# Convolution, recurrence and two norms on one core: a new head, factors kept in PSUM, and transfers by image tile

## The chip, the core and the metric

The kernel runs on one core of a Trainium2 chip. The metric is the device time of one execution in microseconds (us); lower is better. The core's engines are TensorE (PE, and PEld for its weight loads), VectorE (DVE), ScalarE (ACT), GpSimd (POOL) and SyncE (SP), which here issues the DMAs.

## What is computed

The input x is 256 images of 64 channels by 32x32 pixels (64 MB in float32). The images are 4 sequences of 64 steps. Cut to what matters:

```python
# layer 0: group norm, 3x3 convolution to 192 channels, then a gated recurrence over the 64 steps
y = conv3x3(_gn(x), conv_w) + conv_b                     # (4, 64, 3*64, 32, 32)
f_gate, i_gate, h_tilde = split(y, 3)
# h_t = f * h_(t-1) + (1 - f) * g(h_tilde), written with log_sigmoid, cumsum and cumlogsumexp
x = x + h
# layer 1: group norm, then a masked batch norm over the whole batch
v = _gn(x);  m = (v.sum(axis=1) != 0)                    # a mask of each image's pixels
var = variance of v over all unmasked pixels, padded to the fullest image's count
x = x + where(m, v / sqrt(var + EPS), v)
```

The variance needs every image, so the output can only be written after the whole batch has been through layer 0.

## The kernel before

**Tiles.** A group is one time step of the four sequences, 1 MB. It lies as two tiles of 128 partitions x 1024 pixels; a tile holds two images, one in partitions 0 to 63 and one in 64 to 127. `GROUPS` is 64, and a loop body treats four groups.

**First part (to about 1550 us).** For each group SP loads the raw images into `X` (two transfers of 64 partitions x 2 tiles, function `images_of`) and once more one of the two tiles, with its halves exchanged, into `XA`. DVE takes group-norm statistics (`statistics`, `finish`), POOL raises them to the power -0.5 (`rstd`), ACT normalises into `XN` and rounds to `XH` (float16), POOL computes the remainder `XL`. PE convolves in `unit`: three passes of 9 taps (high weight x `XH`, high x `XL`, low x `XH`), each tap as four matmuls of 64x64 on the array's four quadrants. ACT takes the gates from PSUM to `F`, `S`, `Tc`, DVE runs the recurrence on `H` and POOL adds it to `X`. With a lag of one to three groups the second norm makes `Y`, PE sums its channels (`channel_sums`), DVE turns the sums into a mask `MK`, SP stores the mask and loads it back spread over the channels (`MB`), and DVE (`masked`) and ACT (`squares`) collect the sums.

**The head.** `X`, `XA`, the table with the identity and the weights `w_v` are all issued by SP, in this order. DVE first runs `step(-2)`, the statistics of group 0, then prepares the weights (difference, largest magnitude, scale, split into high and low). PE transposes them (36 matmuls), and DVE copies them to `wst`. The starting state `H` comes in four transfers of 64 partitions.

**What stays on the chip.** The groups' sums x + h go to `x1_dram`, but the last `RESIDENT` = 12 stay in `X`. At the end of the first part the first `EARLY` = 9 groups are fetched back into buffers that have fallen free (`early_group`, `fetch_early`), so the second part starts with `KEPT` = 21 groups in SBUF.

**Between the parts.** `last_half` and `finish` close the recurrence and the statistics of group 63. The masks of groups 62 and 63 are left: 62 is stored, loaded back into `MB` and then used by `masked`; 63 is spread by PE from `MK` into PSUM. Then counts, the fold over channels and the power follow, and `first_fixed` lets PE start the second part.

**Second part.** For each group `p` and tile `k`, PE spreads the stored mask `MA` into one of three PSUM tiles (`spread_again`), ACT turns it into a factor in `F` or `S` (`gain`), DVE multiplies (`scale`), and the mean is added by DVE for tile 0 and by ACT for tile 1 (`add_mean`). `put(p)` waits for both tiles and issues two stores of 64 partitions x 2 tiles; from the fourth group on `fetch_x1` follows, which refills a buffer once its store has landed. All of SP's DMAs go through one queue in program order.

## Time and profile before

| | |
|---|---|
| median of three runs | 1871.22 us (1871.03 to 1874.05) |
| profiled execution, its own time | 1871.17 us |
| its span, first to last instruction | 1869.4 us |
| busy: PE, DVE, ACT, POOL | 1675.2, 1635.1, 1202.0, 815.4 us |
| HBM read, written | 191.20 MB, 122.16 MB |

The profiled execution is one of the kernel's usual ones; 1.8 us of its time lie outside the span. Times in the rows are counted from the span's start. A row of the timeline merges neighbouring instructions of one line; what ended the idle time of the engine before it stands in brackets. Shares of busy time are means over parts with different limits, so the stretches have to be looked at one by one.

### The profile page before, as it was taken

The numbers are of one execution on the slowest core, as the hardware profiler recorded it, in microseconds if no ns is written. First come the engines' busy times: TensorE is split into PE (matmuls) and PEld (weight loads), VectorE is DVE, ScalarE is ACT, GpSimd is POOL, SyncE is SP. The second block draws the span as 40 slices with busy tenths as digits, with TensorE's granted clock in tenths as the row PEclk, the third lists the DMA queues.
The fourth block names the chain that finished last, engine by engine and source line by source line (L and its number), as shares of the span: only waits on it lengthen the run. The fifth ranks groups of instructions, "written<-read, shape, count | busy, mean of one in ns | idle before, by whom it ended". The sixth has DMA issues, their size and how long they took to land.

```text
span 1869.4 us, 65782 instructions
## 1 busy us (share of the span) xinstructions
PE 1675.2 (90%) x28465; PEld 858.3 (46%) x28465; DVE 1635.1 (87%) x2763; ACT 1202.0 (64%) x1221; POOL 815.4 (44%) x533
## 2 busy tenths in 40 slices
PE   5999999999999999999999999999999995666430
PEld 3655555555555555555555555565555552000000
DVE  5799999999999999999999999999999988999660
ACT  4566666666666666666666666666666654999760
POOL 4555555555555555555555555555454552000000
PEclk9999999999999999999999999999999997555555
DMA  8355555554545444444545555455433306999999
GB/s 177 93 138 137 138 137 137 130 130 120 137 136 137 133 130 133 132 129 132 137 137 137 137 137 137 137 133 130 106 88 83 88 18 224 345 423 424 423 420 384
DMA packets 99863, 317.25 MB, mean 170 GB/s; under 512 B 11105, under 2 KB 44769, under 8 KB 86305
## 3 DMA queue, kind: packets, MB, share of 16 engines
q1 hardware_dynamic: 99616, 313.41, 55.7%
q8 instruction: 223, 3.65, 0.9%
q14 instruction: 24, 0.19, 0.0%
HBM read 191.20 MB, written 122.16 MB: 168 GB/s over the span
## 4 chain that ended last, share of the span: by engine, by line
PE 82%; DMA 10%; ACT 3%; DVE 2%; issue 1%; SPq 0%; ACTq 0%; DVEq 0%
PE conv L497 78%; PE sums L509 3%; DMA out_dram<-X 2%; DMA out_dram<-XN 1%; DMA out_dram<-XA 1%; DMA out_dram<-MB 1%; DMA out_dram<-H 1%; DMA H<-x_dram 1%; DMA X<-x_dram 1%; DMA XN<-x_dram 1%; ACT F L695 1%; ACT S L695 1%; ACT X L703 1%; DMA XA<-in_x 0%; DMA mask_dram<-MK 0%
## 5 line engine op out<-in xcount | busy, mean ns | idle before, releaser
L497 PE MATMUL conv<-XH,wst 64*64 64x496 f16 (+3 forms) x18432 | 1037.0, 373 | 2.5 <-DVE wst L963 2.5
L497 PEld LDWEIGHTS conv<-XH,wst 64*64 64x64 f16 x18432 | 552.2, 107 | 464.7 <-issue 53.9
L735 POOL TENSOR_TENSOR X<-X,H 128x1024 f32<-128x1024 f32 x127 | 357.7, 2816 | 655.0 <-DVE H L885 655.0
L497 PE MATMUL conv<-XL,wst 64*64 64x496 f16 (+3 forms) x9216 | 536.2, 372 | 0.4 <-issue 0.4
L497 PEld LDWEIGHTS conv<-XL,wst 64*64 64x64 f16 x9216 | 278.8, 107 | 213.1 <-issue 3.9
L627 ACT ACTIVATE S<-conv,both 128x1024 f32<-128x1024 f32 x127 | 153.0, 1204 | 291.3 <-PE conv L497 290.5
L610 ACT ACTIVATE F<-conv,both 128x1024 f32<-128x1024 f32 x128 | 154.3, 1205 | 262.4 <-PE conv L497 262.4
L906 DVE SCALAR_TENSOR_TENSOR Y<-MB,Y 128x1024 f32<-128x1024 f16 x126 | 281.1, 2267 | 1.5 <-DMA MB<-mask_dram 1.5
L726 POOL TENSOR_TENSOR XL<-XN,XH 128x1024 f16<-128x1024 f32 x128 | 270.9, 2140 | 6.9 <-ACT XH L602 6.9
L575 PE MATMUL conv<-MA,wst 32*128 32x512 f16 x256 | 131.1, 616 | 100.7 <-ACT F L695 48.2
L880 DVE TENSOR_TENSOR Tc<-Tc,S 128x1024 f32<-128x1024 f32 x127 | 155.6, 1225 | 56.3 <-ACT Tc L628 55.9
L789 DVE BATCH_NORM_STATS2 bn<-X 128x6 f32<-128x512 f32 x254 | 161.9, 679 | 2.3 <-POOL X L735 2.3
L882 DVE SCALAR_TENSOR_TENSOR S<-F,Tc 128x1024 f32<-128x1024 f32 x127 | 156.8, 1235 | 4.4
L885 DVE TENSOR_TENSOR H<-F,S 128x1024 f32<-128x1024 f32 x127 | 155.9, 1228 | 4.4
L883 DVE TENSOR_TENSOR F<-F,H 128x1024 f32<-128x1024 f32 x127 | 154.4, 1215 | 0.0
L638 ACT ACTIVATE Y<-X,norm 128x1024 f32<-128x1024 f32 x127 | 150.0, 1229 | 5.6 <-POOL norm L750 5.5
L628 ACT ACTIVATE Tc<-conv,both 128x1024 f32<-128x1024 f32 x127 | 152.0, 1197 | 0.0
L647 ACT ACTIVATE Y<-Y 128x1024 f32<-128x1024 f32 x128 | 133.7, 1050 | 4.1 <-DVE Y L906 4.1
L602 ACT ACTIVATE XH<-XN 128x1024 f16<-128x1024 f32 x128 | 127.8, 1051 | 0.0
L742 POOL TENSOR_TENSOR pw<-ve,power 128x4 f32<-128x4 f32 x67 | 83.7, 1249 | 87.9 <-DVE ve L869 87.9
L575 PEld LDWEIGHTS conv<-MA,wst 32*128 32x128 f16 x256 | 16.6, 106 | 214.3 <-ACT F L695 105.6
L593 ACT ACTIVATE XN<-X,norm 128x1024 f32<-128x1024 f32 x64 | 78.6, 1229 | 17.8 <-POOL norm L750 17.8
(146 smaller groups left out, 1239.3 us busy)
## 6 DMA issues: line engine op xcount, KB each, us to landing
X<-in_x SPq DMA_DIRECT2D x128, 512.0 KB, 6.4
x_dram<-X SPq DMA_DIRECT2D x52, 1024.0 KB, 5.9
out_dram<-X SPq DMA_DIRECT2D x72, 512.0 KB, 15.8
XA<-in_x SPq DMA_DIRECT2D x128, 256.0 KB, 7.4
MB<-mask_dram SPq DMA_DIRECT2D x126, 256.0 KB, 4.1
X<-x_dram SPq DMA_DIRECT2D x24, 1024.0 KB, 17.3
Y<-x_dram SPq DMA_DIRECT2D x6, 1024.0 KB, 17.3
out_dram<-Y SPq DMA_DIRECT2D x12, 512.0 KB, 15.8
```

The source lines that it names most:

```text
L497: last = mm(to, wst[rows_of(from_half), TAPS * wpart + tap, outs], source, start=(n == 0), stop=(n == len(PASSES) - 1))
L610: nc.scalar.activation(pixels(F, h), halves(conv[:, bank_pair(0, h), :]), ACT.Sigmoid, bias=both[:, 0, 1:2], scale=both[:, 0, 0:1]).then_i ...
L627: nc.scalar.activation(pixels(S, h), pair, ACT.Sigmoid, bias=both[:, 1, 1:2], scale=both[:, 1, 0:1])
L628: nc.scalar.activation(pixels(Tc, h), pair, ACT.Identity, bias=both[:, 1, 2:3], scale=both[:, 1, 0:1]).then_inc(s["hid_done"], 1)
L726: nc.gpsimd.tensor_tensor(tile_of(XL, g, k), XN[:, k, :], tile_of(XH, g, k), ALU.subtract)\
L735: nc.gpsimd.tensor_tensor(at, at, pixels(H, h), ALU.add).then_inc(s["x1_ready"], 1)
L789: last = v.bn_stats(bn2[:, k, 6 * h:6 * h + 6], x_tile(g, k)[:, h * HALF:(h + 1) * HALF])
L880: v.tensor_tensor(c, c, i, ALU.max).then_inc(s["g_ready"], 1)
L882: v.scalar_tensor_tensor(i, f, 1.0, c, ALU.subtract, ALU.mult)
L883: v.tensor_tensor(f, f, state, ALU.mult).then_inc(s["fh_ready"], 1)
L885: v.tensor_tensor(state, f, i, ALU.subtract).then_inc(s["h_ready"], 1)
L906: v.scalar_tensor_tensor(at, spread_mask, 1.0, at, ALU.mult, ALU.mult, accum_out=keep_of(g, K_S1 + k, 1)).then_inc(s["ym_ready"], 1)
```

## The change

1. **Head.** The first tile of `X` and both halves of `XA` are loaded first; the second tile follows after the table and has its own semaphore (`second_tile_in`), for which only POOL waits. The weights are issued by ACT, on its own queue. DVE does the first four instructions of the weights ahead of the statistics of group 0, the rest behind them. PE runs 8 extra matmuls of 128x512 between the transposes and the wait for `wst`; their result isn't used.
2. **Transfers by image tile.** `X`, `H` and the output move one tile of 128 partitions x 1024 pixels at a time. On the HBM side the access is 2 sequences x 64 channels x 1024 pixels. The images of tile 1 and of `XA` change places for that. `put` stores tile 0 as soon as it is ready, then tile 1.
3. **Last masks.** The masks of both last groups are spread by PE (`spread_last`); the store of mask 62 and four fetches move in SP's order.
4. **Factors in PSUM, 23 kept groups.** ACT writes the factor over the mask in one of four PSUM tiles (`factors`), DVE reads it there, and `F` and `S` are free for two more early groups (`EARLY` = 11). PE waits for DVE (`t_done`) before it overwrites a tile, where it waited for ACT (`gain_ready`).

```diff
-FIRST, EARLY = 6, 9
+FIRST, EARLY = 6, 11
...
+    x_q = x.rearrange("(k e t) c h w -> t k e c (h w)", k=TILES, e=2)
+    out_q = out.rearrange("(k e t) c h w -> t k e c (h w)", k=TILES, e=2)
+    h0_v = h0.rearrange("(k e) c h w -> k (e c) (h w)", k=TILES)
...
-        conv = ctx.enter_context(nc.psum_tensor("conv", [128, 3, PX], f32))
-        sums = ctx.enter_context(nc.psum_tensor("sums", [128, HALF], f32))
-        stat = ctx.enter_context(nc.psum_tensor("stat", [128, HALF], f32))
+        conv = ctx.enter_context(nc.psum_tensor("conv", [128, 4, PX], f32))
+        sums, stat = conv[:, 3, 0:HALF], conv[:, 3, HALF:PX]
...
+        def factors(n):
+
+            return conv[:, n % 4, :]
...
+                for k in range(TILES):
+                    sp.dma_start(X[:, slot + k, :], sequences_of(x_q, g, k)).then_inc(loaded[g.slot(XRING)], 16)
                 for half in range(2):
-                    sp.dma_start(X[rows_of(half), slot:slot + TILES, :], images_of(x_v, g, half))\
-                        .then_inc(loaded[g.slot(XRING)], 16)
-                for half in range(2):
-                    sp.dma_start(XA[rows_of(half), g.slot(2), :], step_of(x_v[2 + half], g))\
+                    sp.dma_start(XA[rows_of(half), g.slot(2), :], step_of(x_v[3 - half], g))\
                         .then_inc(loaded[g.slot(XRING)], 16)
...
+            sp.wait_ge(s["ym_ready"], NT - 2 * TILES)
+            fetch_early(4)
             sp.wait_ge(s["conv_done"], 2 * NT)
...
+            store_mask(last_group + -1)
             for n in range(2, 4):
                 fetch_early(n)
-            step(At(None, GROUPS))
             sp.wait_ge(s["x1_ready"], NT)
-            for n in range(4, 6):
+            for n in range(5, 9):
                 fetch_early(n)
...
             def put(p):
-                sp.wait_ge(s["out0_ready"], p + 1)
-                sp.wait_ge(s["out1_ready"], p + 1)
-                for image in range(2):
-                    sp.dma_start(images_of(out_v, At(None, group_at(p)), image),
-                                 x1_flat(p)[rows_of(image)].rearrange("c (k x) -> c k x", k=TILES))\
-                        .then_inc(out_stored[p % KEPT], 16)
+                for k in range(TILES):
+                    sp.wait_ge(s[f"out{k}_ready"], p + 1)
+                    sp.dma_start(out_q[group_at(p), k], x1_tile(p, k)).then_inc(out_stored[p % KEPT], 16)
...
+            for n in range(8):
+                mm(conv[:, 2, 0:HALF], ident16[:, :], split[:, 0:HALF], start=True, stop=True)
             pe.wait_ge(s["weights_laid"], 1)
...
-                    wait(pe, s["gain_ready"], n - 2)
+                    wait(pe, s["t_done"], n - 3)
                     for h in range(2):
-                        last = mm(conv[:, n % 3, h * HALF:(h + 1) * HALF], spread[rows, place, 2 * k + h, :],
+                        last = mm(factors(n)[:, h * HALF:(h + 1) * HALF], spread[rows, place, 2 * k + h, :],
...
-                    nc.scalar.activation(gains(p)[:, k, :], conv[:, n % 3, :], ACT.Identity,
+                    nc.scalar.activation(factors(n), factors(n), ACT.Identity,
```

Three places show how the order moves. First SP's queue at the very start (names are destination<-source; `small` is the bias). Before:

```order
L357 DMA X<-in_x 64x2x1024 x2
L360 DMA XA<-in_x 64x1024 x2
L398 DMA X<-in_table 128x128
L399 DMA X<-in_L_conv_conv_w 64x576
L400 DMA X<-in_L_conv_conv_w 64x576
L401 DMA X<-in_L_conv_conv_w 64x576
```

And of the change, at the same place:

```order
L393 DMA X<-in_x 128x1x1024
L395 DMA XA<-in_x 64x1024 x2
L396 DMA X<-in_table 128x128
L397 DMA X<-in_x 128x1x1024
L398 DMA small<-in_L_conv_conv_b 64x1
```

What the statistics wait for is 1 MB instead of 1.5 MB of this queue, and the three weight transfers now stand on ACT's queue.

Then SP's queue between the parts (`x_dram` is `x1_dram`). Before, from the first early fetch on:

```order
L422 DMA XN<-x_dram 128x2048
L422 DMA XA<-x_dram 128x2048
L435 DMA wst<-in_spread 128x2176
L422 DMA XH<-x_dram 128x2048
L422 DMA XL<-x_dram 128x2048
L374 DMA mask_dram<-MK 8x512
L384 DMA MB<-mask_dram 64x4x512 x2
L422 DMA Tc<-x_dram 128x2048
L422 DMA H<-x_dram 128x2048
L374 DMA mask_dram<-MK 8x512
L446 DMA MA<-mask_dram 128x512
L422 DMA MB<-x_dram 128x2048
```

And of the change, where the same two fetches of `XN` and `XA` stand just ahead of the first row:

```order
L417 DMA MB<-x_dram 128x2048
L432 DMA wst<-in_spread 128x2176
L372 DMA mask_dram<-MK 8x512
L417 DMA XH<-x_dram 128x2048
L417 DMA XL<-x_dram 128x2048
L417 DMA Tc<-x_dram 128x2048
L417 DMA H<-x_dram 128x2048
L417 DMA F<-x_dram 128x2048
L417 DMA S<-x_dram 128x2048
L372 DMA mask_dram<-MK 8x512
L443 DMA MA<-mask_dram 128x512
L417 DMA Y<-x_dram 128x2048 x2
```

The two loads of the spread mask are gone, one fetch stands ahead of the table `wst`, and after the first mask's store six fetches in a row stand ahead of the last mask's store and of `MA`.

Last PE's rows between the parts (`conv<-MK` is a mask spread into PSUM, `conv<-Y` the channel sums, which lie in `conv`'s fourth tile). Before:

```order
L509 MATMUL sums<-Y,staying 32x512 x8
L556 MATMUL conv<-MK,wst 128x512 x4
L561 MATMUL stat<-count,counting 128x64 x7
L565 MATMUL sums<-end,staying 128x2
L575 MATMUL conv<-MA,wst 128x512 x256
```

And of the change:

```order
L501 MATMUL conv<-Y,staying 32x512 x4
L542 MATMUL conv<-MK,wst 128x512 x4
L501 MATMUL conv<-Y,staying 32x512 x4
L542 MATMUL conv<-MK,wst 128x512 x4
L559 MATMUL conv<-count,counting 128x64 x7
L563 MATMUL conv<-end,staying 128x2
L573 MATMUL conv<-MA,wst 128x512 x256
```

PE has one more group of four matmuls, ahead of the channel sums of group 63.

## Rows read from the trace of the kernel before

**Rows 1.** Busy time by stretch: us, each engine (instructions), PEclk, DMA share, GB/s.
```profile
2.00:24.00 22.00, 2.80 (x40) 2.38 (x44) 10.72 (x47) 4.49 (x6) 5.80 (x6) 1.00 1.03 217
24.00:1549.00 1525.00, 1524.60 (x27923) 831.44 (x27918) 1392.72 (x2449) 971.02 (x1001) 801.34 (x509) 1.00 0.48 125
...
1592.00:1610.00 18.00, 11.43 (x23) 1.51 (x24) 17.98 (x19) 18.00 (x18) 0.00 (x0) 0.50 0.89 265
1640.00:1820.00 180.00, 93.67 (x182) 11.50 (x182) 143.38 (x138) 152.44 (x140) 0.00 (x0) 0.50 1.02 423
1850.00:1860.00 10.00, 0.00 (x0) 0.00 (x0) 0.00 (x0) 0.00 (x0) 0.00 (x0) 0.50 1.03 415
```

**Rows 2.** Timeline of the head: start, us, engine, line, operation.
```profile
10.68 0.69 DVE L801 BATCH_NORM_STATS2 bn<-X 128x6 f32<-128x512 f32 x1 [9.76 <-DMA XA<-in_x]
...
14.38 0.16 DVE L869 SCALAR_TENSOR_TENSOR ve<-dm,pv 128x4 f32<-128x4 f32 x1
...
14.59 0.74 DVE L946 TENSOR_TENSOR X<-X 64x576 f32<-64x576 f32 x1
...
16.53 0.15 DVE L951 TENSOR_SCALAR own<-small 128x1 f32<-128x1 f32 x1
...
18.65 2.38 PE L539 MATMUL conv<-ident,Tc 128*64 128x128 f16 x36 [18.65 <-DVE Tc L956]
...
20.25 4.22 POOL L726 TENSOR_TENSOR XL<-XN,XH 128x1024 f16<-128x1024 f32 x2 [3.43 <-ACT XH L602]
21.07 2.45 DVE L963 COPY wst<-conv 128x128 f16<-128x128 f16 x18 [2.16 <-PE conv L539]
...
23.58 3.97 PE L497 MATMUL conv<-XH,wst 64*64 64x512 f16 x36 [2.54 <-DVE wst L963]
...
24.98 2.00 ACT L671 ACTIVATE S<-H 128x1024 f32<-128x1024 f32 x2 [3.86 <-DMA H<-in_L_conv_h]
...
27.34 2.42 PE L497 MATMUL conv<-XL,wst 64*64 64x512 f16 x36
...
29.59 3.98 PE L497 MATMUL conv<-XH,wst 64*64 64x512 f16 x72
...
34.33 1.19 ACT L610 ACTIVATE F<-conv,both 128x1024 f32<-128x1024 f32 x1
...
37.43 1.20 ACT L627 ACTIVATE S<-conv,both 128x1024 f32<-128x1024 f32 x1 [1.92 <-PE conv L497]
```

**Rows 3.** Timeline between the parts, the same columns.
```profile
1572.69 1.94 PE L509 MATMUL sums<-Y,staying 128*32 128x512 f32 x8 [10.67 <-ACT Y L638]
...
1574.38 1.23 DVE L906 SCALAR_TENSOR_TENSOR Y<-MB,Y 128x1024 f32<-128x1024 f16 x1 [1.48 <-DMA MB<-mask_dram]
...
1575.80 0.69 DVE L893 TENSOR_SCALAR_CACHE_REDUCE MK<-sums 128x512 f16<-128x512 f32 x1
...
1577.80 1.22 DVE L906 SCALAR_TENSOR_TENSOR Y<-conv,Y 128x1024 f32<-128x1024 f32 x1
...
1581.23 0.33 SPq L446 DMA_DIRECT2D MA<-mask_dram  x1
```

**Rows 4.** Busy time by stretch between the parts, columns as in rows 1.
```profile
1566.00:1568.00 2.00, 0.00 (x0) 0.00 (x0) 1.97 (x4) 0.00 (x0) 0.00 (x0) 0.50 1.04 438
...
1594.00:1596.00 2.00, 0.90 (x3) 0.12 (x2) 2.00 (x3) 2.00 (x3) 0.00 (x0) 0.50 0.96 215
```

**Rows 5.** Timeline of the second part's start.
```profile
1590.33 1.15 ACT L703 ACTIVATE XN<-XN,kept 128x1024 f32<-128x1024 f32 x1
...
1591.56 1.32 SPq L461 DMA_DIRECT2D out_dram<-XN  x2
```

**Rows 6.** Timeline in the second part, where it isn't short of data.
```profile
1612.00 2.12 PE L575 MATMUL conv<-MA,wst 32*128 32x512 f16 x4 [1.10 <-ACT F L695]
...
1615.23 2.12 PE L575 MATMUL conv<-MA,wst 32*128 32x512 f16 x4 [1.10 <-ACT S L695]
```

More of the change, by code:

```diff
@@ L393, in step @@
                 load(g + 3)
-            load(At(None, 0))
-            taps = CH * TAPS
-            sp.dma_start(once, table[:, 0:C_STAY]).then_inc(s["weights_in"], 16)
-            sp.dma_start(X[0:CH, WT, 0:taps], w_v[0:CH, :]).then_inc(s["weights_in"], 16)
-            sp.dma_start(X[0:CH, WT + 1, 0:taps], w_v[CH:2 * CH, :]).then_inc(s["weights_in"], 16)
-            sp.dma_start(X[CH:128, WT, 0:taps], w_v[2 * CH:3 * CH, :]).then_inc(s["weights_in"], 16)
+            sp.dma_start(X[:, 0, :], x_q[0, 0]).then_inc(loaded[0], 16)
+            for half in range(2):
+                sp.dma_start(XA[rows_of(half), 0, :], x_v[3 - half, 0]).then_inc(loaded[0], 16)
+            sp.dma_start(once, table[:, 0:C_STAY]).then_inc(s["ident_in"], 16)
+            sp.dma_start(X[:, 1, :], x_q[0, 1]).then_inc(s["second_tile_in"], 16)
             sp.dma_start(small[0:CH, 0:1], b_v[0]).then_inc(s["bias_in"], 16)
@@ L405, in _ @@
             load(At(None, 1))
-            for seq in range(SEQS):
-                half, k = ((0, 0), (1, 0), (1, 1), (0, 1))[seq]
-                sp.dma_start(H[rows_of(half), k, :], h0_v[seq]).then_inc(s["h0_in"], 16)
+            for k in range(TILES):
+                sp.dma_start(H[:, k, :], h0_v[k]).then_inc(s["h0_in"], 16)
             sp.dma_start(staying[:, :], table[:, C_STAY:]).then_inc(s["consts_in"], 16)
@@ L541, in _, with spread_last @@
             last.then_inc(s["transposed"], 1)
+            for n in range(8):
+                mm(conv[:, 2, 0:HALF], ident16[:, :], split[:, 0:HALF], start=True, stop=True)
             pe.wait_ge(s["weights_laid"], 1)
-            for n in range(GROUPS + 2):
+            def spread_last(g, banks):
+                pe.wait_ge(s["mask_ready"], g.value(1, 1))
+                for k in range(TILES):
+                    for h in range(2):
+                        rows = slice(64 * k + 32 * h, 64 * k + 32 * h + 32)
+                        last = mm(conv[:, banks[k], h * HALF:(h + 1) * HALF], wst[rows, BLOCKS, :],
+                                  MK[rows, g.slot(2), :], start=True, stop=True)
+                    last.then_inc(s["last_spread"], 1)
+            for n in range(GROUPS + 1):
                 if n == TILES:
@@ L551, in _ @@
             pe.wait_ge(s["hid_done"], NT + 1)
-            pe.wait_ge(s["mask_ready"], GROUPS)
-            for k in range(TILES):
-                for h in range(2):
-                    rows = slice(64 * k + 32 * h, 64 * k + 32 * h + 32)
-                    last = mm(conv[:, k, h * HALF:(h + 1) * HALF], wst[rows, BLOCKS, :],
-                              MK[rows, last_group.slot(2), :], start=True, stop=True)
-                last.then_inc(s["last_spread"], 1)
+            spread_last(last_group + -1, (0, 1))
+            channel_sums(last_group)
+            pe.wait_ge(s["ym_ready"], NT - TILES - 1)
+            spread_last(last_group, (2, 0))
             pe.wait_ge(s["counts_ready"], 1)
@@ L733, in add_h @@
                 wait(pool, s["h_ready"], g.value(2, h + 1))
+                if g.i is None and g.plus == 0:
+                    pool.wait_ge(s["second_tile_in"], 16)
                 at = x_pixels(g, h)
@@ L797, in statistics @@
                 if fresh.exists():
-                    dve.wait_ge(loaded[fresh.slot(XRING)], fresh.round(XRING, 64, 64))
+                    short = 16 if fresh.slot(XRING) == 0 else 0
+                    dve.wait_ge(loaded[fresh.slot(XRING)], fresh.round(XRING, 64, 64 - short))
                     for k in range(TILES):
```

48 lines of the change are left out of this document (23 added, 25 removed).

## The prediction

> **What bounds the kernel now.** I read the busy times of a few stretches first. The reader should see two parts there. In the first part PE is busy for 1524.60 of 1525 us, and the DMA engines for 0.48 of the time; in the second they are busy for 1.02 and move 423 GB/s [rows 1]. So the first part can only be shortened where PE doesn't work yet, in its first 24 us; the second is bytes divided by a rate. The timeline of the head comes next. The reader is to see two chains that meet at the convolution: the statistics of group 0 begin when `XA` has landed (10.68 us), lead to `ve` (14.38) and end in `XL` (20.25 + 4.22 = 24.47 us); the weights, behind the statistics on DVE, lead to the transposes at 18.65 and to `wst` at 23.52, and the convolution starts at 23.58 [rows 2]. Then the timeline between the parts, where a mask that makes a round trip through HBM holds DVE up for 1.48 us [rows 3], and the start of the second part, where the DMA engines are 0.89 busy but move only 265 GB/s in 18 us [rows 1].
>
> **A rate that matters twice.** The same busy DMA engines move 217 GB/s in the head and 215 GB/s at the first stores, but 438 GB/s during the early fetches and 415 GB/s with many stores outstanding [rows 1, 4]. The first two move one transfer of 64 partitions after another, the fetches use 128 partitions; but they also have rows twice as long, so the trace doesn't say which counts. The stores at 415 GB/s have the same shape as those at 215, so short rows alone aren't the reason. I take the width of a transfer as the likelier one. The Trainium skill (SBUF — State Buffer, section Door 1, the DMA port swizzle) says that 64 adjacent partitions reach only half of the ports, which fits the 217 against 438 GB/s; by it a one-tile load of 0.52 MB would take 1.2 us, by the rate of the head's row 2.4 us.
>
> **The head.** The statistics wait for 1.05 MB instead of 1.57 MB, with 0.44 MB of weights beside them on ACT's queue. Before, 1.57 MB at 217 GB/s are 7.2 us, so 3.4 of the 10.68 us are issue and landing. Now: all 1.49 MB at 217 give 6.9 us, a start at 10.3; all at 438 give 3.4 us, a start at 6.8. With the `X` tile at 438 (1.2 us) and the rest, partly in different halves, in about 3.8 us I take 8.5, a gain of 2.2. The four weight instructions ahead of it (14.59 to 16.53, 1.94 us [rows 2]) fit before that if the weights land by 6.5; if they came last, they would delay the statistics by up to 1.9 us.
> - `ve` at 12.2, `XL` complete at 24.47 - 2.2 = 22.3.
> - Weights: `L951` to the transposes took 2.1 us, the cast of the identity 0.2; so transposes at 14.6, done at 17.0, `wst` laid at 19.5.
> - The 8 extra matmuls. The first 36 matmuls of the convolution took 3.97 us, later 72 took 3.98 [rows 2]: four run side by side, so nine steps of 512 columns cost 0.44 us each at first and 0.22 later, the lower and the upper of TensorE's two levels, though the column of the granted clock says 1.00 throughout. PE had been idle for 2.54 us. Eight steps at 0.44 take 3.5 us and end at 20.5; if the upper level comes in meanwhile, at 19.5. The first pass then costs 2.0 us and ends at 21.5 to 22.5, about when `XL` is there. If the clock stays low it ends at 24.4.
> - So the second pass starts at 22.4 instead of 27.34, and its own slow start (2.42 us where 36 matmuls later take 2.0) goes too: 5.3 us.
> - What is late next: PE's third unit needs `F`, which was ready at 35.5, while the second unit ended at 37.4 [rows 2]. Now PE wants it at about 32.1. `F` stands on ACT behind `XN` and `XH` of group 1, these behind the statistics of group 1, which follow the copies to `wst` (4.0 us earlier): 31.5. `H`, for which ACT waited until 24.98, lands near 18 by the same rates and is covered. A margin of 0.6 us; I take 5.2 for the head, with 3.0 (the narrow rate, or a slow clock) and 6.5 as bounds. PE then never waits in the first part, so this gain stays.
>
> **In the loop** nothing changes on PE; loads come in other shapes, with the DMA half idle: 0, as long as a tile lands in less than a group's 24 us.
>
> **The last masks.** `masked` of group 62 starts at once instead of at 74.38 (plus 1500, as in all that follows). It was ready at 72.9, so 1.48 us are free. But the mask of group 63 needs the sums, 72.69 + 1.94 = 74.63, while it ran at 75.80 behind `masked` [rows 3]: now 74.75. Gain 1.0. The mask from PSUM costs 1.22 us as from SBUF (1.23) [rows 3]. The extra four matmuls run while PE waits for the sums. Bounds 0 and 1.5.
>
> Six fetches now stand ahead of the last mask's store. The last four are issued near 67.6; with two before them, 6.3 MB at 438 GB/s from about 64 end at 79, so the 8 KB land near 80.5 and `MA` near 83 (it was issued at 81.23 [rows 3]). DVE wants it only after its first group, near 89. Nothing, but up to 2 us if those fetches ran at 215. The other two fetches (2.1 MB, 4.9 us) follow by 88 and are through before the first store.
>
> **The second part.** It begins 1.0 us after the shift above. Tile 0 can be stored when DVE has it, which is when ACT starts with tile 1 (90.33), not at 91.56 [rows 5]: 1.2 us. Two groups less are fetched in it, 2.1 MB at 423 GB/s: 4.9 us; the fetches themselves lie in DMA time that was idle. Then its start: 18 us at 265 GB/s lack 6.7 us of work at 423. Now computing sets the pace, one group in 3.23 us [rows 6], 325 GB/s, for the 11 us until refills join in; that lacks 2.6 us, and about 1 us goes for the first landing. I take 3.0 saved, between 0 (the width doesn't matter) and 4.1. The factors in PSUM add no wait: PE, ACT and DVE take 1.2, 1.2 and 1.3 us for a tile, 3.7 us for a round, for which four PSUM tiles allow 6.5. ACT writes over what it reads, which no row shows; I take the same time as to SBUF. If it were 0.1 us slower, only the 11 us would notice.
>
> **Sum.** 5.2 + 1.0 + 1.2 + 4.9 + 3.0 = 15.3 us. The span of 1869.4 becomes 1854.1, the time 1855.9 with the 1.8 us outside it. The profiled execution (1871.17) and the median (1871.22) are the same, so this compares with the median directly.
>
> **Rivals.**
> - *A, as above*: 1850 to 1860 us. Chance 0.5.
> - *B, the width of a transfer doesn't set its rate.* For it: only the mean over many transfers is seen, and the fetches differ in row length too. Against it: 215 and 415 GB/s for the same stores. Then the statistics start 0.4 us earlier only, `XL` ends at 24.1, the head gives 3.3, the start of the second part 0: 10.4 in all, 1861 us. Chance 0.2.
> - *C, slower: a tile's transfer is spread over a few of the 16 DMA engines only.* The mechanism: the tile's HBM side counts 2 sequences first, then 64 channels, where each transfer before counted 64 or 128 rows first. If an engine's share is cut along that first count, two engines do the work. Price: 423 GB/s over 16 are 26.4 GB/s each; half a tile takes 9.9 us on its engine. 128 stores are 1270 us, the refills' share on the same engines another 100, against 278 us now: 1090 more. In the loop two tiles take 19.8 us a group, and the rest of the 0.48 x 24 us some 6.6: 26.4 us against 24, so the loads become the bound there and cost about 150. In all near 3100 us. It decides as soon as fewer than about 13 engines serve a store (67 MB at 26.4 GB/s each beside 100 us of refills). For it speaks no row, since no transfer of the kernel before has such a first count; against it none either. Chance 0.17. The Trainium skill (DMA: Bandwidth & Descriptors, the section on why a DMA increments its semaphore by 16) states that the number of engines is the largest up to 16 that divides the slowest count of both sides, which is 2 here; no row of this trace can show it.
> - *D, a new wait eats most of the gain*: `F` late in the head, or `MA` late between the parts (2 us), or a slow PSUM factor. 1862 to 1868 us. Chance 0.08.
> - *E*, the rest: 0.05, half of it slower or no change.
>
> **The numbers.** The likeliest is A, 1856 us. A, B, D and half of E lie between 1846 and 1868; C is left out with 0.17. A's own range is 1850 to 1860. A measurement tells 0.2% (3.7 us) from no change. Faster: A, B, D and half of E, 0.80. Same 0.02. Slower: C and the rest, 0.18.
>
> **What would show it.** The first statistics at 8.5 and not 10.3 (A against B), with 400 GB/s or more in single slices of the head; the second pass near 22.4, with 72 matmuls in 4.0 us from the first; the first store 7.4 us earlier (near 1584) and 325 GB/s behind it; PE without gaps from there to 1545; 41 refills. C would show at once: the first statistics after 12 us, DMA busy at 0.1 while `X` lands, landings of 10 us for half a megabyte, and a second part of over 1000 us. The forecast is wrong if a store's landing grows, if PE waits for `F` in the head, or if the rate of the second part isn't 423 GB/s any more.

## The result, and the profile after

| | before | changed kernel |
|---|---|---|
| time, median (runs) | 1871.12 us (4) | 3745.97 us (4) |
| span of the profiled execution | 1869.4 us | 3745.3 us |
| ratio to before | | 2.001, 95% interval 1.998 to 2.004 |
| DMA engines busy, groups' loop | 0.48 | 0.26 |
| one group of the loop | 24.0 us | 37.3 us |
| from the channel sums of group 62, PE's last work before it waits between the parts, to the end | 308.5 us | 1406.4 us |

The change doubles the time. Rival C of the prediction came about. The busy times by stretch, in the columns of [rows 1], are those of the head, the loop, one stretch in which nothing but `X` lands, the second part, and its last stores:

```profile
2.00:24.00 22.00, 0.00 (x0) 0.00 (x0) 7.51 (x25) 1.49 (x2) 1.93 (x3) 1.00 0.32 87
...
24.00:1000.00 976.00, 682.20 (x11452) 329.41 (x11456) 525.45 (x993) 395.85 (x404) 345.93 (x211) 0.84 0.26 85
...
990.00:1000.00 10.00, 10.00 (x196) 5.32 (x188) 0.00 (x0) 3.15 (x3) 0.17 (x1) 1.00 0.13 51
...
2370.00:3700.00 1330.00, 124.17 (x242) 15.16 (x240) 194.24 (x187) 202.86 (x186) 0.00 (x0) 0.50 0.21 81
...
3700.00:3745.00 45.00, 0.00 (x0) 0.00 (x0) 0.00 (x0) 0.00 (x0) 0.00 (x0) 0.50 0.12 51
```

The reader should look at the last two columns first. No engine computes in the last 45 us, only stores are in flight, and yet the DMA engines are busy for 0.12 of the time, where before they were at 1.03 [rows 1]. 0.12 of 16 engines is two engines; they move 51 GB/s, 26 each, and 415 GB/s over 16 is 26 each as well. The engines work at their old pace, but two of them work. PE now waits for three tenths of the loop, and its granted clock falls to 0.84 on average.

The timeline of one group of the loop, on SP, DVE and ACT (start, us, engine, line, operation), shows how that reaches PE:

```profile
1012.14 1.35 SPq L356 DMA_DIRECT2D X<-in_x  x2
1013.68 8.45 SPq L358 DMA_DIRECT2D XA<-in_x  x2
1022.49 0.68 SPq L372 DMA_DIRECT2D mask_dram<-MK  x1
1038.05 1.48 SPq L382 DMA_DIRECT2D MB<-mask_dram  x2
1039.85 0.36 SPq L366 DMA_DIRECT2D x_dram<-X  x1
1049.46 1.35 SPq L356 DMA_DIRECT2D X<-in_x  x2
```
```profile
1037.78 0.69 DVE L804 BATCH_NORM_STATS2 bn<-X 128x6 f32<-128x512 f32 x1 [15.32 <-DMA XA<-in_x]
...
1046.70 2.37 ACT L636 ACTIVATE Y<-X,norm 128x1024 f32<-128x1024 f32 x2 [12.58 <-POOL norm L752]
...
1049.13 1.93 PE L501 MATMUL conv<-Y,staying 128*32 128x512 f32 x8 [10.55 <-ACT Y L636]
1050.99 3.97 PE L489 MATMUL conv<-XH,wst 64*64 64x512 f16 x36
```

From the issue of `X` at 1012.14 the statistics wait until 1037.78, 25.6 us. From there it is 11.7 us over `ve`, `norm` and `Y` to the next issue of `X` at 1049.46. The load into the ring waits for `y_ready` of the group that frees the buffer, and that group's `norm` comes out of the same `finish` as that of the group just landed, so it waits for the landing too. 25.6 + 11.7 = 37.3 us is the group's time. The last eight groups go to buffers of their own, and their loads don't wait for `y_ready`: in the same trace `X` is then issued some 28.3 us apart (2051.91, 2079.96, 2108.28, 2136.88). No store of `x1` stands in SP's queue in this stretch either, so it alone doesn't prove the chain. The first 36 matmuls behind the wait take 3.97 us and not about 2.0: the wait costs the upper of TensorE's two levels as well.

The head, the answer to [rows 2], is late in all its steps, since the weights and `XA` share the engines with the tiles:

```profile
10.61 0.75 DVE L946 TENSOR_TENSOR X<-X 64x576 f32<-64x576 f32 x1 [9.69 <-DMA X<-in_L_conv_conv_w]
...
17.98 0.69 DVE L804 BATCH_NORM_STATS2 bn<-X 128x6 f32<-128x512 f32 x1 [5.45 <-DMA XA<-in_x]
...
32.54 3.98 PE L489 MATMUL conv<-XH,wst 64*64 64x512 f16 x36 [3.72 <-DVE wst L966]
...
36.30 2.83 PE L489 MATMUL conv<-XL,wst 64*64 64x512 f16 x36
```

The second pass starts at 36.30 and not 27.34, 9.0 us late. Between the parts, beside [rows 3], all is as hoped: from the sums of group 62 to the first factors it takes 22.75 us where it took 23.86.

```profile
2338.86 1.06 PE L501 MATMUL conv<-Y,staying 128*32 128x512 f32 x8
...
2361.61 4.73 PE L573 MATMUL conv<-MA,wst 32*128 32x512 f16 x10 [1.54 <-DVE MA L1030]
```

So the ledger of the 1876 us is: 9 in the head, 769 in the loop (the sums of group 62 come 778 us late), -1 between the parts, and 1099 in the second part. In that part SP's queue shows each store at the pace of two engines; these rows take the place of [rows 5], in a stretch with refills:

```profile
2895.65 10.15 SPq L450 DMA_DIRECT2D Y<-x_dram  x1
2905.85 11.17 SPq L455 DMA_DIRECT2D out_dram<-XH  x2
2917.07 4.86 SPq L450 DMA_DIRECT2D Y<-x_dram  x1
2921.97 18.94 SPq L455 DMA_DIRECT2D out_dram<-XL  x2
```

A group's two stores are 1.05 MB, 2.5 us at 423 GB/s. They hold SP's queue for 11 and 19 us; my reading is that it can hand on no more than two engines work off.

### The profile page after: what moved, and what is told of

It is laid out like the page before. It is cut to its first block, busy times and chain, and to the rows that moved or that the text cites. A ratio compares the mean times of both kernels' runs of the same rounds, so it can differ in the third digit from the quotient of the medians.

```text
span 3745.3 us, 65582 instructions
## 1 busy us (share of the span) xinstructions
PE 1802.9 (48%) x28477; PEld 825.5 (22%) x28477; DVE 1565.8 (42%) x2763; ACT 1205.2 (32%) x1221; POOL 862.1 (23%) x533
## 4 chain that ended last, share of the span: by engine, by line
issue 32%; SPq 22%; POOL 13%; DMA 10%; DVE 5%; ACT 4%; PE 3%; POOLq 0%; ACTq 0%; DVEq 0%
SPq L455 11%; SPq L450 9%; DMA XA<-in_x 6%; POOL XL L726 6%; POOL X L737 3%; DMA X<-x_dram 3%; POOL pw L744 3%; SPq L358 2%; PE conv L489 2%; ACT conv L695 1%; POOL norm L750 1%; ACT Y L636 1%; DVE H L888 1%; DVE Tc L883 1%; DVE S L885 1%
## 5 line engine op out<-in xcount | busy, mean ns | idle before, releaser
L489 PE MATMUL conv<-XH,wst 64*64 64x496 f16 (+3 forms) x18432 | 1103.1, 391 | 27.1 <-ACT F L608 23.3
L489 PEld LDWEIGHTS conv<-XH,wst 64*64 64x64 f16 x18432 | 532.2, 112 | 619.2 <-issue 172.2
L501 PE MATMUL conv<-Y,staying 128*32 128x512 f32 x512 | 118.5, 1016 | 629.2 <-ACT Y L636 629.2
L804 DVE BATCH_NORM_STATS2 bn<-X 128x6 f32<-128x512 f32 x64 | 44.4, 694 | 901.4 <-DMA XA<-in_x 901.4
L744 POOL TENSOR_TENSOR pw<-ve,power 128x4 f32<-128x4 f32 x67 | 129.9, 1939 | 926.9 <-DVE ve L872 926.9
L489 PEld LDWEIGHTS conv<-XL,wst 64*64 64x64 f16 x9216 | 259.7, 108 | 237.3 <-issue 12.0
L1043 DVE SCALAR_TENSOR_TENSOR X<-X,kept,conv 128x1024 f32<-128x1024 f32 x72 | 89.0, 1277 | 461.9 <-DMA X<-x_dram 460.9
L703 ACT ACTIVATE X<-X,kept 128x1024 f32<-128x1024 f32 x36 | 42.8, 1190 | 458.9 <-DVE X L1043 458.9
L791 DVE BATCH_NORM_STATS2 bn<-X 128x6 f32<-128x512 f32 x254 | 161.8, 678 | 2.3 <-POOL X L737 2.3
L501 PEld LDWEIGHTS conv<-Y,staying 128*32 128x32 f32 x512 | 12.7, 137 | 658.0 <-ACT Y L636 651.8
```

What stands on the lines that cost most here:

```text
L489: last = mm(to, wst[rows_of(from_half), TAPS * wpart + tap, outs], source, start=(n == 0), stop=(n == len(PASSES) - 1))
L744: nc.gpsimd.tensor_tensor(pw[:, :], ve[:, :], power[:, :], ALU.pow).then_inc(s["power_done"], 1)
L791: last = v.bn_stats(bn2[:, k, 6 * h:6 * h + 6], x_tile(g, k)[:, h * HALF:(h + 1) * HALF])
```

## The experiments

Sixteen kernels ran; they are told here by question, not in the order of time. A kernel with a ratio was timed five times or more, and the ratio is to the kernel before on the same chip; the others ran once. Spans are those of the profiled execution.

### Which of the new transfers cost what

**Both directions in halves.** Every tile is moved by two transfers of 64 partitions:
```
-  sp.dma_start(X[:, slot + k, :], sequences_of(x_q, g, k))           # for k
+  sp.dma_start(X[rows_of(half), slot:slot + TILES, :], images_of(x_v, g, half))  # for half; sequences half, half + 2
-  sp.dma_start(out_q[group_at(p), k], x1_tile(p, k))
+  sp.dma_start(out_q[group_at(p), k, half], x1_tile(p, k)[rows_of(half)])        # for half
```


> The changed kernel with each tile of X and of the output moved in two transfers of 64 partitions (one per sequence), all else as changed. Theory (few DMA engines per transfer by tile): the loss disappears and the rest of the change shows its own worth. If tiles moved in two halves also run at about 430 GB/s, 1856 us; if two halves at once run at 215 GB/s as the pairs of the kernel before did, 1861 us. Rival (the loss is in another part: the head, the order of last masks, factors in PSUM, 23 kept groups): the time stays above 1900 us.

Measured: 1887.74 us, ratio 1.0087 (1.0073 to 1.0100). The doubling is gone, so it lay in the transfers by tile alone. But the kernel is still slower than before, by 16 us, which neither theory had.

**One direction each.** The same edits, one at a time.

> Only the stores of the output in halves, loads still by tile. Theory: the second part falls back to about 270 us, the loop stays at about 35 us per group; first part near 2290 us, in all 2530 to 2600 us. Rival (the loop is slow for another reason than the loads by tile): cannot be told by this run alone, the next one tells it.

> Only the loads of X in halves, stores still by tile. Theory: the loop goes back to 24 us per group and ends near 1550 us; the second part stays store-bound at 22.7 us per group, 64 groups, about 1450 us; in all near 3030 us. Rival (PE's clock, factors in PSUM or another part slows the loop): the loop stays above 30 us per group.

Measured: 2688.7 us with split stores alone, 2966.6 us with split loads alone. Against 1887.7 the loads by tile cost 801 us and the stores by tile 1079 us; together 1880, and the changed kernel is 1858 above. In the run with split loads PE is busy for 299.8 of 300 us in the loop (24 us per group); the rival there falls. With split stores the loop stays as it was, at 37.5 us per group (3520 matmuls in 300 us where 5504 ran before). The "about 35 us" in the first of these expectations (34 and 34.4 in two later ones) was my misreading of an average that included the last groups. With it, that total came out above its 2530 to 2600 us; the other came out below its 3030 us, as the second part took 1406 us from the sums of group 62 on, and not 1450.

### The rate by shape

```
+  def mixed(count, n):          # count images apart in memory x 128/count channels
+      return img[n:n + step * (count - 1) + 1:step, 0:128 // count, :]
+  put(tile[:, n, :], mixed(count, n))        # four of a kind, then a wait for all
```


> No computation at all: only transfers of 512 KB between memory and SBUF, four of each kind in flight, waited for before the next kind. Theory (the number of DMA engines of a transfer is the largest divisor up to 16 of the slower side's first count): memory views of 2 sequences x 64 channels 53 GB/s, 4 x 32 106, 8 x 16 212, 16 x 8 and 128 x 1 and the contiguous 128 rows 424 GB/s; halves of 64 partitions alternating: 430 GB/s if the width of one transfer does not matter, 215 if it does; two tiles on each of two queues: 53 GB/s if both queues use the same two engines, 106 if not. A small transfer of 8 KB behind one tile of two sequences lands after it, about 20 us after its issue if it has a piece on the two engines, 2 us if not; stores as loads. Rival (the memory address pattern, not the number of engines, is slow): the DMA share of each kind is near 1 and not 2/16.

Busy times by stretch of this run (us, POOL, PEclk, DMA share, GB/s): memory views of 2 x 64, 4 x 32, 8 x 16, 16 x 8 and 128 x 1 rows, halves alternating, two tiles on each of two queues, stores of 2 x 64:

```profile
8.00:40.00 32.00, 0.00 (x0) 1.00 0.13 53
48.00:66.00 18.00, 0.00 (x0) 1.00 0.26 104
74.00:80.00 6.00, 0.00 (x0) 1.00 0.51 209
86.00:90.00 4.00, 0.00 (x0) 1.00 1.05 262
98.00:100.00 2.00, 0.00 (x0) 1.00 1.03 418
114.00:120.00 6.00, 0.00 (x0) 1.00 1.04 230
140.00:174.00 34.00, 0.00 (x0) 1.00 0.13 53
198.00:234.00 36.00, 0.00 (x0) 1.00 0.13 53
```

A first count of 2, 4 and 8 gives a share of 0.13, 0.26 and 0.51 and 53, 104 and 209 GB/s: 2, 4 and 8 of 16 engines, 26 GB/s each. The rival, a slow pattern of addresses, would have shown busy engines; it falls for these three. Two queues together move 53 GB/s, so both use the same two engines. The Trainium skill (DMA: Bandwidth & Descriptors, the section on why a DMA increments its semaphore by 16) says that the number of engines is the largest up to 16 that divides the slowest count of both sides; these rows agree with it. One figure missed: 16 x 8 keeps all engines busy but moves 262 GB/s and not 424, while 128 single rows reach 418. Why is open; the two differ in more than their count, as the 16 images lie 4.2 MB apart in memory and the single rows 0.5 MB. The question about the 8 KB stays open too: the step with them behind one tile of two sequences took 12.3 us, but it waits for both.

The second such run measures the width of a transfer and the side of SBUF (partitions 0 to 63 or 64 to 127):

```
+  put(halves[64 * half:64 * half + 64, n, :], img[64 * half + n])    # halves, for half
+  act.dma_start(split[64:128, n, :], img[64 + n])                    # the other side, from ACT's queue
```


> No computation, only transfers between memory and SBUF, 1 or 2 MB of each kind, waited for before the next kind. Loads, then stores: whole tiles of 128 partitions, contiguous in memory (370 to 400 GB/s); halves of 64 partitions alternating in one queue; pairs of two images on 64 partitions alternating; halves of one side of SBUF only; the two sides at once from two queues. Theory (a 64-partition transfer reaches only half of SBUF's ports, and one queue works through its transfers in order): one side only 215 GB/s; alternating in one queue 215 to 260 for loads; two queues at once near 400. Rival (the number of pieces, not the side, is what costs): one side only is as fast as the two sides alternating and the two queues change nothing. Stores of halves from one queue: 0.8 to 0.95 us of issue each, 280 GB/s; from two queues at once near 400 GB/s if the issue is what limits them, 280 if the transfer is.

Loads of whole tiles, halves alternating, pairs alternating, one side only, two sides from two queues; then stores of halves, pairs, whole tiles, and two sides from two queues:

```profile
3.00:7.00 4.00, 0.00 (x0) 1.00 1.01 404
11.00:18.00 7.00, 0.00 (x0) 1.00 1.01 236
23.00:30.00 7.00, 0.00 (x0) 1.00 1.04 222
34.00:37.00 3.00, 0.00 (x0) 1.00 1.08 231
41.00:48.00 7.00, 0.00 (x0) 1.00 1.04 255
52.00:55.00 3.00, 0.00 (x0) 1.00 0.86 280
61.00:68.00 7.00, 0.00 (x0) 1.00 0.98 262
71.00:75.00 4.00, 0.00 (x0) 1.00 1.01 406
78.00:83.00 5.00, 0.00 (x0) 1.00 0.99 337
```

A load of 64 partitions runs at 222 to 236 GB/s, whether the next one goes to the other side or not, and the second queue brings 255 only, where I had expected near 400. Pairs are as many bytes as a whole tile (404 GB/s) and gain nothing, so for loads the width of one transfer counts, as the prediction took it, against rival B; the two queues were a miss. The Trainium skill (SBUF — State Buffer, section "Can I just issue two DMAs to hit both halves?") says that two concurrent ones, one a side, came to 6% more than one; 255 against 231 GB/s, 10%, is near it. For stores it is different: pairs begin at 262 GB/s here, but the same shape ran at 415 in the kernel before's last stores [rows 1]. The stores at 415 stood in a long run, those at 262 were the only four; the reason wasn't tested.

### Where the split kernel lost time

Its last stores are 48 on SP's queue, and the engines have gaps beside them:

```profile
1835.77 45.76 SPq L466 DMA_DIRECT2D out_dram<-X  x48
```
```profile
1835.00:1881.00 46.00, 0.00 (x0) 0.00 (x0) 0.00 (x0) 0.00 (x0) 0.00 (x0) 0.50 0.83 274
```

One issue takes 0.95 us and moves 262 KB, which is 275 GB/s. Before, one of 524 KB took 1.46 (34.98 us for 24). At 415 GB/s these 12.6 MB would take 30.3 us and not 45.8, so 15.5 us are lost here. So the stores go back to pairs, two issues per group after both tiles:
```
-  for k in range(TILES): for half in range(2):
-      sp.dma_start(out_q[group_at(p), k, half], x1_tile(p, k)[rows_of(half)])
+  for image in range(2):
+      sp.dma_start(images_of(out_v, At(None, group_at(p)), image), x1_flat(p)[rows_of(image)]...)
```


> The changed kernel with X loaded in halves of two sequences and the output stored in halves of both tiles together (two transfers of 512 KB per group, after both tiles), as the kernel before moved them; head, last masks, factors in PSUM and 23 kept groups as changed. Theory (the split stores of 256 KB lose in the queue that issues them, 0.95 us each, 48 in the last 45.8 us, 275 GB/s; not in the rest of the change): the last stores go at 415 GB/s again; against before the head gives 2.5, the masks 1.1, two groups fewer fetched 4.9 us, so the time is 1860 to 1864 us. Rival (PE's wait for DVE's subtraction with the factors in PSUM, 57.3 us over 68 waits in the run with split stores, bounds the second part): the time stays at 1875 us or above, and the DMA share of the second part is below 0.95.

Measured: 1863.95 us, ratio 0.9959 (0.9946 to 0.9973), span 1861.8. As expected, the last stores are back at the old rate:

```profile
1820.00:1850.00 30.00, 0.00 (x0) 0.00 (x0) 0.00 (x0) 0.00 (x0) 0.00 (x0) 0.50 1.03 418
```

PE's wait for DVE's instruction in `scale`, which subtracts the mean and multiplies by the factor, is still there (57.3 us in 68 waits), so that wait is no bound. The second part is 22.6 us shorter than with split stores (279.8 against 302.4 us from the first factors). The last stores are 15.5 of them; the rest lies ahead of them, in part beside the refills, where split stores moved 417 GB/s and pairs move 423. This kernel holds all of the change except the width of the transfers of `X` and of the output (`H` is still loaded by tile, but its 128 rows follow each other in memory), and it is faster than before. Everything below starts from it.

```
-  act.dma_start(X[0:CH, WT, 0:taps], w_v[0:CH, :])      # and two more, of ACT's queue
+  sp.dma_start(X[0:CH, WT, 0:taps], w_v[0:CH, :])       # behind load(At(None, 0)) and the constants
-  for n in range(8): mm(conv[:, 2, 0:HALF], ident16[:, :], split[:, 0:HALF], ...)
+  step(At(None, -2))                                    # on DVE ahead of the weights, not behind four of them
```


> As the kernel with pairs, but the head in the old order: X and XA of group 0, the constants and the weights in one queue, statistics ahead of the weights' preparation, no extra matmuls. Theory (the new head gives 2.5 us): 2 to 3 us slower than with the new head, 0.1 to 0.15%, and the second pass of the convolution starts near 27.3 us. Rival (the head's gain is lost again in the loop, as 2 us of it were in the run with all transfers split): no difference in the start of the first part's end.

Measured: 1865.15 us, ratio 0.9965 (0.9951 to 0.9978): 1.2 us slower, with intervals that overlap. The heads of the two (new, then old), and the sums of group 62 in each:

```profile
16.33 2.36 PE L545 MATMUL conv<-ident,Tc 128*64 128x128 f16 x36 [16.33 <-DVE Tc L972]
18.62 2.53 PE L549 MATMUL conv<-Tc,ident 128*128 128x512 f16 x8
21.23 2.10 PE L503 MATMUL conv<-XH,wst 64*64 64x512 f16 x36
24.34 2.10 PE L503 MATMUL conv<-XL,wst 64*64 64x512 f16 x36 [1.01 <-POOL XL L740]
...
1559.26 1.07 PE L515 MATMUL conv<-Y,staying 128*32 128x512 f32 x8
```
```profile
18.39 2.35 PE L544 MATMUL conv<-ident,Tc 128*64 128x128 f16 x36 [18.39 <-DVE Tc L964]
23.29 3.66 PE L502 MATMUL conv<-XH,wst 64*64 64x512 f16 x36 [2.55 <-DVE wst L971]
26.78 2.07 PE L502 MATMUL conv<-XL,wst 64*64 64x512 f16 x36
...
1560.01 1.06 PE L514 MATMUL conv<-Y,staying 128*32 128x512 f32 x8
```

The second pass starts 2.4 us earlier with the new head, the sums of group 62 come 0.75 us earlier. In this trace the rest is lost on the way, part of it where PE stands idle for 1.3 us between 1300 and 1500 us without a wait on another engine (0.3 with the old head). But one trace each doesn't tell it: in the seven traces with this head and `X` in halves (with or without the extra matmuls), the idle time in this stretch is 0.0 to 1.3 us and the sums of group 62 come between 1557.3 and 1560.2, where the old head has 1560.0 and the kernel before 1561.0. So the 2.4 us at the second pass are shown, what reaches the end is not, and what makes the idle time is open.

```
-  for n in range(8): mm(conv[:, 2, 0:HALF], ident16[:, :], split[:, 0:HALF], start=True, stop=True)
```


> As the kernel with pairs, without the 8 extra matmuls behind the weights' transposes. Theory (PE stands 2.5 us ahead of the convolution and starts it at the lower clock, 3.66 us for its first 36 matmuls instead of 2.10, as in the run with the old head): first pass 1.5 us longer, and the second pass starts at 24.3 us all the same or up to 0.6 us later, as it waits 1.0 us for POOL's XL. Rival (the transposes alone keep the upper clock): first pass 2.10 us.

Measured: 1861.96 us, span 1860.2. The first pass takes 3.77 us instead of 2.10, and the second starts at 24.67 instead of 24.34: both as the theory had it. The extra matmuls keep the upper of TensorE's levels, but the pass behind them waits 1.0 us for `XL` then. They are worth 0.3 us in the head, and no difference in the time that one execution could show.

```
-FIRST, EARLY = 6, 11
+FIRST, EARLY = 6, 9
```


> As the kernel with pairs, but 21 kept groups instead of 23: the two groups that come last into Y are fetched in the second part like the others. Theory (the second part runs at the DMA ceiling of 420 GB/s from end to end, so bytes set its length): two groups of 1 MB more are fetched, 2.1 MB at 420 GB/s, 5.0 us longer, near 1869 us. Rival (these fetches hide in the time before the first store, as the transfers do not run at the ceiling there): 0 to 2 us longer.

Measured: 1866.97 us, ratio 0.9973 (0.9963 to 0.9984), 3.0 us more than with 23 kept groups. By the traces the second part, from the first factors to the end, takes 279.8 us with 23 (1582.00 to 1861.8) and 284.2 with 21 (1581.02 to 1865.2), 4.4 us; the prediction had 4.9. The intervals of the two ratios overlap, so the difference rests on the traces.

```
+  if p < 4: for k in range(TILES): sp.wait_ge(s[f"out{k}_ready"], p + 1)
+      sp.dma_start(out_q[group_at(p), k, image], x1_tile(p, k)[rows_of(image)])      # for image
```


> As the kernel with pairs, but the first four groups of the second part are stored tile by tile in halves of 64 partitions (256 KB), so that a tile goes as soon as it is ready; pairs from the fifth on. Theory of the prediction (a tile stored earlier starts the stores 1.2 us earlier, and at the ceiling the end follows): 1 to 1.5 us faster than pairs, near 1862.7 us. Rival (SP's issue of twice as many stores, 0.95 us each, eats it): no difference or 1 us slower.

Measured: 1862.69 us, ratio 0.9951 (0.9937 to 0.9964), the fastest of the kernels that were timed in rounds. The intervals of this and of pairs overlap. In the traces the second part takes 280.0 us (1580.89 to 1860.9) against 279.8: the first store does come earlier, 5.5 us behind the first factors (1586.41) and not 6.75 (1588.75), and the end doesn't. The first part happened to be 1.1 us shorter in this execution. So the earlier store is worth nothing here.

### Why the loop takes 37.3 us and not 26

The two engines need 19.8 us for a group's `X`; the DMA share of 0.26 over 37.5 us and 16 engines is 156 us of engine time, of which 116 are other transfers, 7.3 us per engine. That makes 27.1 us, if the other transfers are spread evenly. The following theories were tried on the kernel with split stores and `X` by tile, whose loop takes 37.5 us; the two edits that cut the chains were then put together.

```
   store_mask(g + -2)
-  spread_mask(g + -2)
   store(g + -1)
   load(g + 3)
+  spread_mask(g + -2)
```


> The kernel with split stores and loads by tile, but in each step of the loop the group's X is asked for ahead of the masks' read back from memory (mask store, x1 store, load, mask spread) instead of behind it. Theory (with loads by tile, the mask store's pieces lie in the two busy engines behind 20 us of X, SP waits for it to land, and only then asks for the next X, so that the two engines stand empty meanwhile): the two engines never run dry and the loop falls from 34 us per group to 26 to 30 us. Rival (34 us is what the DMA engines need for these transfers): it stays at 34 us per group, and the DMA share at 0.26.

Measured: 3381.8 us. The theory falls, and in the other direction: the loop takes 50.5 us per group (`X` issued at 1013.84 and 1064.32). DVE now waits 30.09 us for the mask's read back, behind `X`:

```profile
1042.22 1.23 DVE L911 SCALAR_TENSOR_TENSOR Y<-MB,Y 128x1024 f32<-128x1024 f16 x1 [30.09 <-DMA MB<-mask_dram]
```

```
-  store_mask(g + -2); spread_mask(g + -2)         # SP, in its step
+  forget(g, 0); mask_to_memory(g + -2)            # ACT, in its step
+  normal2(g + -1); mask_from_memory(g + -2)
```


> The kernel with split stores and loads of X by tile, but the mask's store to memory and its reads back are issued from ACT's queue in the loop, not from SP's behind the tiles of X. Theory (in SP's queue the mask's transfers stand behind up to 20 us of X in the two busy engines; in another queue their pieces take turns with X's): the loop falls from 34.4 us per group to 26 to 29 us, the time from 2689 to 2150 to 2350 us. Rival (the engines, not the queue, make them wait; or X of the next group is asked for too late): the loop stays above 32 us.

Measured: 2694.6 us, as with the masks in SP's queue (2688.7), and 38.2 us per group (`X` issued at 1022.97 and 1061.16). The theory falls again: the masks' way was not the chain. Reading this run's timeline gave the next one, the chain shown above: landing of `X` and `XA`, statistics, `norm`, `Y`, next load.

```
-  sp.dma_start(X[:, slot + 1, :], sequences_of(x_q, g, 1))
+  sp.dma_start(X[rows_of(half), slot + 1, :], step_of(x_v[2 + half], g))      # for half
```


> The kernel with split stores, in which tile 0 of X is loaded by tile and tile 1 in two halves of 64 partitions. Theory (each group's load is asked for only when the statistics of the group before it in the ring are used, so that a group costs the landing of X and XA plus the chain from the statistics to the next load, 25.6 + 11.7 us in the trace of the changed kernel; masks play no part): the landing falls by 9.9 us less some 1 us for the halves, so 28 to 29 us per group in place of 37.5, about 2250 us in all. Rival (only what exceeds 24 us of engine time counts, and one tile needs 10 us): 24 us per group, 1885 us in all.

Measured: 2221.76 us, 30.0 us per group. In this trace `X` is issued at 1026.82, the statistics run at 1045.10 and the next `X` is issued at 1056.87: 18.3 + 11.8 us. The landing was 1.3 us longer than expected, the chain is as stated. A landing of 18.3 us is well below 24, and the loop is slowed all the same: the rival falls.

```
+  sp.dma_start(X[:, slot, :], sequences_of(x_q, g, 0))...       # then XA, as before
+  sp.dma_start(X[:, slot + 1, :], sequences_of(x_q, g, 1)).then_inc(second[g.slot(XRING)], 16)
```


> The kernel with split stores and both tiles of X loaded by tile, as in the changed kernel, but in the order X tile 0, XA, X tile 1, with a semaphore of its own for tile 1, which is waited for only where H is added to it: the statistics need no tile 1. The engines carry the same bytes in the same number of pieces. Theory (the chain is landing plus 11.7 us): the landing that the statistics wait for falls from 25.6 to about 13 us, the chain to 25 us, and what bounds the loop is then the two engines' own work, 19.8 us of X and 5 to 7 us of the rest: 26.4 to 28 us per group, 2100 to 2200 us in all. Rival (37.5 us is what the engines need, or the mask's way behind X sets it): 36 us or more, 2600 us or more.

Measured: 2477.3 us, 34.8 us per group. The landing fell to 15.8 us (1026.89 to 1042.69), but the next load came only at 1061.72. SP's timeline shows why:

```profile
1029.92 3.04 SPq L375 DMA_DIRECT2D mask_dram<-MK  x1
1053.04 1.52 SPq L385 DMA_DIRECT2D MB<-mask_dram  x2
1054.92 0.36 SPq L369 DMA_DIRECT2D x_dram<-X  x1
1061.72 0.57 SPq L356 DMA_DIRECT2D X<-in_x  x1
```

The mask's store lands behind tile 1, SP waits for it, then issues `x1`'s store, and the load waits for that to land. A second chain lay just under the first. So both are cut at once:

> The kernel with split stores, both tiles of X by tile, with tile 1 behind XA on its own semaphore, and the mask's transfers issued from ACT's queue: both edits together, of which the second alone changed nothing (38.2 us per group) and the first alone gave 34.8. Theory (two chains hang over each other: landing of X to the statistics and on to the next load, 37.3 us; and, when that one is short, the mask's store behind X's pieces, x1's store behind it in SP's order, and the load that waits for its landing, 34.8 us; with both cut, only the two engines' own work is left, 19.8 us of X and 7.3 of the rest): 27 to 29 us per group, about 2150 to 2230 us in all. Rival (the engines are slower than counted, 34 to 35 us per group): 2480 us.

Measured: 2210.9 us; loads at 1021.71, 1049.75 and 1078.47, 28.0 and 28.7 us per group. With both chains cut, what the engines' own work makes (27.1) is nearly reached. So of the 37.3 us about 27 are engine work and 10 are what the chain from landing to next load adds, and the mask's chain stands ready 2.5 us below it (34.8). The rival falls.

Last, back on the kernel with pairs and with the first four groups stored by tile, the extra matmuls are taken out once more:

> The kernel with pairs, with the first four groups stored tile by tile, and without the 8 extra matmuls of the head: the best parts so far together. Theory (the extra matmuls are worth nothing, since the second pass waits for POOL's XL anyway): same as with them, 1861 to 1863 us, 0.5% faster than before. Rival (the upper clock in the first pass is worth its 1.5 us): 1864 us.

Measured: 1864.86 us, ratio 0.9961 (0.9947 to 0.9975), the same as with the extra matmuls within the intervals. The median is the rival's 1864 rather than the theory's 1861 to 1863, but its five runs spread from 1861.2 to 1865.3, so neither is shown.

## Why the prediction was wrong

The forecast was 1856 us, the time is 3746. The step that failed is the choice between A and C. The prediction costed a tile at 438 GB/s (1.2 us) in the head, gave "0, as long as a tile lands in less than a group's 24 us" for the loop, and took the second part's 423 GB/s over, all from rows of other shapes. It named the right mechanism in C, that the memory side counts 2 sequences first and two engines do the work, but gave it 0.17, because no row of before had such a shape. The runs show 53 GB/s for it, a DMA share of 0.13.

By steps:
- **C's price for the second part** was 1090 us; it is 1099 (1406.4 + 1.1 against 308.5 from the sums of group 62, less what the masks gain). The split of the stores alone gives 1057 to 1079. Right in its size. Two details around it are off. "Each transfer before counted 64 or 128 rows first" leaves out the mask's store, which counts 8, though its 8 KB can show no rate. And the number of engines below which the stores decide comes out of C's own figures as 14, not 13: 67.1 MB in 178 us at 26.4 GB/s each.
- **C's price for the loop** was 150 us, at 26.4 us a group; it is 769 at 37.3. Mis-sized: I took the engines' work (27.1 by the trace) for the group's time. The loads of all but the last eight groups stand in a chain with 11.7 us of computing, since each is asked for when the one before has been used; the runs with one tile by tile and with both chains cut show it. For the same reason the condition in step "In the loop" was wrong in itself: the landing may take 24 - 11.7 = 12.3 us, not 24.
- **The head**, where transfers by tile are taken out: the forecast was 5.2 us, and it is 3.0 at the second pass (24.34 against 27.34) in the kernel with pairs. The statistics start at 10.42 in the run with all split, and not 8.5, as `X` comes in halves at some 230 GB/s and the weights (8.47) stand ahead. Of the 3.0 us, 1.7 are left at the sums of group 62 in this trace, and 0.8 to 3.7 in the seven traces named above. "PE then never waits in the first part, so this gain stays" missed: PE waits 1.0 us for `XL`, and here it is idle for another 1.3 us later on. That `F` and the clock need watching was right, and both held.
- **The last masks**: the forecast was 1.0, measured are 1.1 (23.86 to 22.75 us, the same in five traces). Right.
- **The second part**, with pairs: 4.9 for two groups fewer, measured 4.4 by the traces and 3.0 by the medians. 1.2 for the tile stored earlier: measured 0 at the end, though the first store does come 1.25 us earlier. 3.0 for its start: with pairs there is no whole-tile store to gain from, and with halves it lost. The factors in PSUM add no time: ACT starts its pairs of factors at 1601.43, 1604.65 and 1607.86 us, 3.2 us a group, and before at 1601.03, 1604.25 and 1607.46; it takes 2.3 us for two tiles into PSUM as it did into SBUF: right.
- **In sum**, the change with its transfers undone gives 7.6 us of span where the prediction's sum, without what rested on the whole tile's rate, had about 11: 1.7 + 1.1 + 4.8 against 5.2 + 1.0 + 4.9.
- **The rate that matters twice**: taken as the width of the transfer. Right for loads (404 against 222 to 236 GB/s), but a width of 128 partitions that comes as 2 x 64 in memory runs at 53.

## What to carry to other kernels

Before two narrow transfers are made one wide one, count its access pattern on the memory side: the number of engines followed the first count, here 2 of 16, and a rate from a row of another shape says nothing about it. A transfer is hidden only if its landing plus the whole chain to the next request fits in the period, so look up which event asks for the next load. Where plain arithmetic on a change gives a mechanism that would make it slower, and no row contradicts that, give it more than a stray rival's chance, above all when it is the dearest one.

## What the runs showed of the hardware that I had not expected

- Engines by first count: 2, 4, 8 give 53, 104, 209 GB/s (share 0.13, 0.26, 0.51), for loads; 53 for stores with 2, and 53 for two queues together.
- 16 images x 8 rows: all engines busy (1.05), yet 262 GB/s; 128 images x 1 row: 418. Their spacing in memory differs too (4.2 and 0.5 MB).
- Loads of 64 partitions: 222 to 236 GB/s; with both sides from two queues 255.
- One issue on SP's queue takes 0.95 us for a store of 262 KB, so that one queue moves 275 GB/s with them; in the second run with transfers alone two queues moved 337 GB/s.
- Eight matmuls of 512 columns behind the transposes turned a first pass of 3.66 to 3.77 us into one of 2.10.
